# A recommendation tower on one core: orders written call by call, and a last quarter linked in four parts

## The chip, the cores and the metric

The kernel runs on one core of one Trainium2 chip. The metric is the device time of one execution in microseconds (us). The core has a matrix engine (PE, with its weight loads shown apart as PEld), a vector engine (DVE), a scalar engine (ACT), a general engine (POOL) and a queue engine (SP). Each takes its instructions in the order in which the program issues them, and they meet through semaphores.

## The reference, cut to what matters

For each of 512 samples, 26 table rows of 64 numbers are gathered, projected to 128 numbers, normalised, mixed over the 26 features into 32 vectors, and normalised again. With the normalised dense vector x they make 33 vectors, whose 528 inner products go through a 512-wide layer, a normalisation and three dense layers.

```python
x = layer_norm(dense_t @ Wd.T, gd, bd)
y = layer_norm(jnp.einsum('bnd,ed->bne', sparse_t, Ws), gs, bs)
y = jnp.einsum('bne,pn->bep', y, Wsi)
y = layer_norm(y, gsi, bsi)
y = jnp.swapaxes(y, 1, 2)
T = jnp.concatenate([x[:, None, :], y], axis=1)
Z = jnp.einsum('bnd,bmd->bnm', T, T)
Zflat = Z[:, TRIL_I, TRIL_J]
out = layer_norm(Zflat @ Wl.T, gl, bl)
...
h = jnp.concatenate([z, r_dense_t], axis=1)
h = jnp.maximum(h @ W_top1 + b_top1, 0.0)
h = jnp.maximum(h @ W_top2 + b_top2, 0.0)
y = h @ W_top3
```

Here `sparse_t` is the stack of gathered rows, and of `out` the first 384 columns are kept. All arithmetic is in 32-bit floats.

## The kernel before

The batch is cut into four quarters of 128 samples, and a quarter into units: four of 2 x 16 samples each in the first three quarters, and in the last three of 2 x 16 and two of 2 x 8, 17 in all. The gathered rows come in pairs of tiles of 128 x 64, 13 pairs a quarter; a unit takes them in strips of one or two pairs, 32 strips in all (0 to 31). POOL issues the 104 gathers one after another; `gathered[r]` tells when strip r is in SBUF.

A strip passes through `stage_t` (PE transposes each pair into bank `pT`), `copy_embT` (ACT), `stage_u` (PE multiplies with the Gram matrix of the centred projection), `product` and `sum1` (DVE: the sum of squares of each row), `root1` (ACT), `invert1` and `scale1` (DVE: the row times its reciprocal deviation, into `embs`). A unit then passes through `stage_m` (PE: mixing over features), `copy_m` (ACT), `stage_p` (PE: projection into `pA`), `affine2` (DVE), `square2` (ACT), `sum2` (DVE), `root2` (ACT), `invert2` and `norm2` (DVE, into `tx`), `stage_z` (PE: the inner products of one sample are a product of 32 rows by 34 columns; four samples lie on four strips of 32 rows of the PSUM bank `pZ`), `copy_cross` (ACT), and `permute` for 32 samples, called a part (PE: 16 products of 32 rows that bring samples onto columns), `copy_lower` (ACT) and `copy_upper` (DVE).

Once a quarter has its four parts, the link follows: `link` (PE: five products of 512 columns into `pL`), `link_means` (DVE: mean and variance), `root_link` (ACT), `link_norm` (DVE, into `zn`), `transpose_z` (PE), `copy_hz` (ACT: gain and shift), `top1_dense` and `top1` (PE: the dense features and the link's output times the first top weights, into `pW`), `relu1` (ACT), `top2` with its bias product (PE), `dot3` (DVE). In the last quarter the link to `dot3` are a `finish` of their own on each engine, after everything else, and its dense products use the banks `pM`, `pA` and `pT`.

The order on each engine is written by hand as one function `step(s)`, which runs over 20 steps with fixed lags: at step s it takes the strips of unit s, mixes unit s-1, normalises unit s-2 and crosses unit s-3; the links of quarters 0, 1 and 2 hang on the steps that begin 7 steps after the quarter's first. `keep_warm` adds products of zeros on PE, four at the start and nine of 512 columns in steps 2 to 6. SP loads the weights in a fixed order, held back by waits on some strips.

## Time and profile before

| | us |
|---|---|
| median of three runs (186.64 to 188.88) | 188.79 |
| the profiled execution | 188.32 |
| its span, first to last instruction | 186.5 |
| PE busy in the span | 162.6 |
| DVE busy | 128.8 |
| ACT busy | 79.0 |
| POOL busy | 105.1 |

The profiled execution's own time is 1.8 us more than its span. Busy time is a share over stages that have different limits: POOL works only while gathers are issued, and the last tenth of the span runs one thing after another. So the sums are made by stretches, from the timeline. A product of 32-bit floats shows in the trace as two matmul records, so "x8" is four products.

### The profile page before, as it was taken

To read this page: it belongs to the slowest core of one execution; us is meant where nothing else is said; L and a number is where in the kernel's file an instruction comes from. 1 tells how busy PE (TensorE), PEld (TensorE's weight loads), DVE (VectorE), ACT (ScalarE), POOL (GpSimd) and SP (SyncE) were. 2 spreads that over 40 slices of the span, in tenths; PEclk is the share of its full clock that TensorE was granted. 3 is DMA by queue.
4 is the path that set the end of the run, shared out by engine and by line. 5 is a ranking of instruction groups with operands and counts; after the bars stand their busy time and mean duration, and the time that the engine had idled before them with its cause. 6 is when DMAs were issued, how large, how long until landed. Compare 5 with 4: busy or idle time off the path is not lost.

```text
span 186.5 us, 5487 instructions
## 1 busy us (share of the span) xinstructions
PE 162.6 (87%) x2205; PEld 110.9 (59%) x2205; DVE 128.8 (69%) x292; ACT 79.0 (42%) x219; POOL 105.1 (56%) x108
## 2 busy tenths in 40 slices
PE   6834787898599996999999999999999997988594
PEld 3523545365337563649796574879757395773193
DVE  4872847899556898769888887999888486420502
ACT  3111144274315376717559271765827156410100
POOL 2777778877778777777877887777770000000000
PEclk9996579999789999999999999999999999999859
DMA  4664165511111111111111111111110000000000
GB/s 106 177 206 137 27 190 165 146 28 27 30 25 28 25 28 25 30 26 27 32 30 26 23 32 21 33 27 26 32 21 11 0 4 5 4 2 0 0 0 0
DMA packets 7954, 8.30 MB, mean 44 GB/s; under 512 B 3998, under 2 KB 4697, under 8 KB 7929
## 3 DMA queue, kind: packets, MB, share of 16 engines
q0 software_dynamic: 3328, 3.41, 9.0%
q1 hardware_dynamic: 4457, 4.49, 8.0%
q8 instruction: 17, 0.28, 0.6%
q14 instruction: 8, 0.07, 0.1%
q10 hardware_dynamic: 144, 0.05, 0.1%
HBM read 7.94 MB, written 0.00 MB: 43 GB/s over the span
## 4 chain that ended last, share of the span: by engine, by line
PE 41%; POOL 18%; issue 15%; DVE 14%; ACT 8%; DMA 2%; DVEq 0%; ACTq 0%
POOL emb L360 18%; PE pL L540 7%; PE pL L410 4%; DVE y L941 4%; PE pT L472 3%; PE pX L524 3%; PE pM L484 3%; PE pW L576 3%; ACT sq L717 3%; PE pL L538 2%; PE pZ L511 2%; ACT h L757 2%; PE pA L496 2%; DVE prod L904 2%; PE pW L564 2%
## 5 line engine op out<-in xcount | busy, mean ns | idle before, releaser
L360 POOL DMA_INDIRECT emb<-in_tables,rows_sb x104 | 104.9, 1008 | 34.4 <-issue 31.4
L472 PE MATMUL pT<-gram,embT 128*128 128x128 f32 x104 | 20.1, 309 | 4.7 <-ACT embT L698 4.3
L704 ACT ACTIVATE std<-ss,eps 128x4 f32<-128x4 f32 (+1 forms) x32 | 9.3, 292 | 33.3 <-DVE ss L912 33.2
L951 DVE TENSOR_REDUCE ss<-sq 128x32 f32<-128x1024 f32 (+1 forms) x17 | 19.7, 1156 | 5.4 <-ACT sq L717 5.4
L941 DVE SCALAR_TENSOR_TENSOR y<-pA,gs_sb,shift 128x1024 f32<-128x1024 f32 (+1 forms) x17 | 20.6, 1213 | 3.0 <-PE pA L496 3.0
L472 PEld LDWEIGHTS pT<-gram,embT 128*128 128x128 f32 x104 | 15.5, 201 | 11.4 <-ACT embT L698 7.8
L484 PE MATMUL pM<-mix_sb,embs 128*128 128x192 f32 (+4 forms) x130 | 21.7, 311 | 0.0
L463 PE MATMUL pT<-eye_sb,emb 128*128 128x128 f32 x52 | 12.9, 314 | 9.6 <-DMA emb<-in_tables,rows_sb 9.2
L484 PEld LDWEIGHTS pM<-mix_sb,embs 128*128 128x128 f32 x130 | 20.4, 200 | 0.0
L966 DVE TENSOR_TENSOR tx<-y,rstd 128x1024 f32<-128x1024 f32 (+1 forms) x17 | 19.8, 1162 | 0.6
L463 PEld LDWEIGHTS pT<-eye_sb,emb 128*128 128x128 f32 x52 | 6.4, 155 | 22.5 <-DMA emb<-in_tables,rows_sb 12.8
L904 DVE TENSOR_TENSOR prod<-pT,emb 128x256 f32<-128x256 f32 (+1 forms) x32 | 11.8, 368 | 10.5 <-PE pT L472 10.5
L717 ACT ACTIVATE sq<-y 128x1024 f32<-128x1024 f32 (+1 forms) x17 | 17.2, 1009 | 3.4 <-DVE y L941 3.3
L496 PE MATMUL pA<-m_sb,ws_sb 64*128 64x512 f32 (+1 forms) x68 | 18.3, 616 | 0.0
L698 ACT ACTIVATE embT<-pT 128x256 f32<-128x256 f32 (+1 forms) x32 | 10.9, 342 | 17.2 <-PE pT L463 17.1
L729 ACT ACTIVATE crossed<-pZ 128x272 f32<-128x272 f32 (+1 forms) x17 | 10.6, 622 | 10.0 <-PE pZ L511 10.0
L540 PE MATMUL pL<-wl_sb,pairsT 128*128 128x512 f32 x32 | 14.7, 592 | 0.0
L511 PE MATMUL pZ<-tx 128*32 128x34 f32 x1024 | 13.6, 199 | 1.2 <-DVE tx L966 1.2
L511 PEld LDWEIGHTS pZ<-tx 128*32 128x32 f32 x1024 | 11.3, 109 | 4.7 <-issue 2.5
L928 DVE TENSOR_TENSOR embs<-emb,rstd 128x256 f32<-128x256 f32 (+1 forms) x32 | 12.4, 389 | 1.1
L912 DVE TENSOR_REDUCE ss<-prod 128x4 f32<-128x256 f32 (+1 forms) x32 | 11.8, 370 | 1.3 <-DVE prod L904 0.2
L524 PE MATMUL pX<-crossed,eye_sb 128*32 128x64 f32 (+1 forms) x512 | 11.8, 231 | 0.6 <-ACT crossed L729 0.5
(110 smaller groups left out, 211.5 us busy)
## 6 DMA issues: line engine op xcount, KB each, us to landing
emb<-in_tables,rows_sb POOLq DMA_INDIRECT x104, 2.4
w_sb<-in_w SPq DMA_DIRECT2D x5, 256.0 KB
wl_sb<-in_wl SPq DMA_DIRECT2D x4, 256.0 KB, 4.1
dense_sb<-in_dense SPq DMA_DIRECT2D x1, 512.0 KB, 3.4
w_sb<-in_w SPq DMA_DIRECT2D x1, 512.0 KB
fold_sb<-in_fold SPq DMA_DIRECT2D x1, 256.0 KB
wsi_sb<-in_wsi SPq DMA_DIRECT2D x1, 208.0 KB, 2.4
wd_sb<-in_wd SPq DMA_DIRECT2D x1, 128.0 KB, 3.7
```

Of the source, the lines that this page charges most:

```text
L360: pool.indirect_dma_start(emb[:, q, pair, D_SPARSE * half:D_SPARSE * (half + 1)], None, tables[:, :], bass.IndirectOffsetOnAxis(rows_sb[:, ...
L463: mm = pe.transpose(pT[:, P * (k - lo):P * (k - lo + 1)], emb[:, UNITS[n].q, k, :], eye_sb[:, :])
L472: mm = pe.matmul(pT[:, 2 * P + P * k:2 * P + P * (k + 1)], embT[:, r % 2, P * k:P * (k + 1)], gram[:, :], start=True, stop=True)
L484: mm = pe.matmul(pM[:, PROJ * first:PROJ * (first + count)], embs[:, u.q % 2, t, :], mix_sb[:, col:col + count, :].rearrange("p b c -> p ( ...
L496: mm = pe.matmul(pA[:, 512 * half:512 * half + w], ws_sb[rows, :], m_sb[rows, n % 2, 0:w], start=True, stop=True)
L511: mm = pe.matmul(pZ[rows, at:at + CROSS], tx[:, first + i, 1:1 + PROJ], tx[:, first + i, :], start=True, stop=True)
L524: mm = pe.matmul(pX[PROJ * j:PROJ * (j + 1), PG * (PERM * b4 + lo):PG * (PERM * b4 + hi)], eye_sb[:, PROJ * b4:PROJ * (b4 + 1)], crossed[: ...
L540: mm = pe.matmul(pL[:, :], pairsT[:, q, k, :], wl_sb[:, k, :], start=False, stop=k == PAIR_TILES - 1)
L717: act.activation(sq2[:, n % 2, 0:w], y2[:, n % 2, 0:w], ACT.Square).then_inc(squared2, 1)
L941: dve.scalar_tensor_tensor(y2[:, n % 2, 0:2 * u.size].rearrange("e (h b) c -> e h (b c)", h=2), pA[:, :].rearrange("e (h w) -> e h w", h=2 ...
L951: dve.tensor_reduce(ss2[:, n % 2, 0:w], sq2[:, n % 2, 0:w], AX.X, ALU.add).then_inc(summed2, 1)
L966: dve.tensor_tensor(tx[:, first:first + w, 1:1 + PROJ], y2[:, n % 2, 0:w], rstd2[:, n % 2, 0:w, None].broadcast_to([E, w, PROJ]), ALU.mult ...
```

## The change

The function `step` and `finish` are gone; each engine's calls are written out one by one. The names of the calls are kept, and these are changed or new:

- `scale1` goes from DVE to ACT: a strip's one DVE instruction becomes one ACT instruction of 64 columns for each gathered tile, two or four a strip.
- The link weights are centred once (`shift_wl`, `scale_wl`, `scale_link`), so that the link's output has mean zero. `link_means` and `link_norm` become a square with its sum on ACT (`root_link`), `invert_link` (DVE) and `scale_z` (ACT).
- The dense part of the first top layer is made early: for quarters 0 to 2 by `first_dense` (eight products of 384 columns, kept in `dense1`), added by `sum_h1` (DVE) before `relu1`; the link's shift goes, with the dense part of the last quarter, through `dense_parts` (for each of four parts 20 products of 32 rows by 128 columns), kept by `keep_dense_parts`.
- The last quarter is linked by parts of 32 samples: `link_part`, `turn_u`, `top1_part`, `turn_h1`, `top2_part` on PE, with the work of a part on products of 32 rows that lie on four strips of rows; the deviation is summed by `sum_u` and multiplied in by `add_h1`, after the top layer's product.
- The bias of the second top layer is added on DVE (`dot3`, `dot_part`); samples within a quarter are numbered by parts; `norm2` is written as two instructions, `place_x` as four; `crossed` keeps two quarters; `idle_products` (256 columns of zeros) take the place of `keep_warm` after the start; five loads are added on SP and three moved ahead.

```diff
-        crossed = sb("crossed", [P, QUARTERS, CROSS, GROUPS])
+        crossed = sb("crossed", [P, 2, CROSS, GROUPS])
...
             sp.dma_start(upper_sb[:, :], upper).then_inc(upper_in, 16)
+            sp.dma_start(b1_sb[:, :], b1).then_inc(dense1_in, 16)
+            for k in range(KZ, KTOP):
+                sp.dma_start(w1_sb[:, k, :], w1[:, k, :]).then_inc(dense1_in, 16)
...
+            sp.dma_start(bl_rep[:, :, :], bl_cols).then_inc(top_in, 16)
+            sp.dma_start(b1_part[:, :], b1_parts).then_inc(top_in, 16)
...
-            sp.dma_start(b2_sb[:, :], b2).then_inc(top_in, 16)
+            sp.dma_start(b2_rep[:, :], b2.broadcast_to([P, H2])).then_inc(top_in, 16)
             sp.dma_start(w3_rep[:, :], w3.broadcast_to([P, H2])).then_inc(top_in, 16)
-            sp.wait_ge(pW_free, QUARTERS + 1)
+            sp.dma_start(same_sb[:, :], same).then_inc(top_in, 16)
+            sp.dma_start(b2_part[:, :], b2_parts).then_inc(top_in, 16)
+            sp.dma_start(w3_part[:, :], w3_parts).then_inc(top_in, 16)
+            sp.wait_ge(y_ready, QUARTERS)
...
+            def idle_products(units, products):
+
+                after(pe, m_ready, units)
+                for _ in range(products):
+                    pe.matmul(pM[:, 0:2 * P], zeros[:, 0:P], zeros[:, 0:2 * P], start=True, stop=True)
...
+            def first_dense(c):
+
+                if c == 0:
+                    pe.wait_ge(dense1_in, 16 * (1 + KD))
+                after(pe, dense1_ready, c)
+                for k in range(KD):
+                    mm = pe.matmul(pL[:, 0:LAST * QB], w1_sb[:, KZ + k, P * c:P * (c + 1)], dense_sb[:, k, 0:LAST * QB],
+                                   start=k == 0, stop=k == KD - 1)
+                mm.then_inc(dense1_made, 1)
+
...
+            def dense_parts(r):
+
                 pe.wait_ge(top_in, TOP_LOADS)
-                if q < LAST:
-                    pe.wait_ge(pW_free, q + 1)
-                for c in range(lo, hi):
-                    for k in range(KZ, KTOP):
-                        pe.matmul(top1_out(q, c), w1_sb[:, k, P * c:P * (c + 1)], dense_q(q, k - KZ),
-                                  start=k == KZ and (c == 0 or q == LAST), stop=False, skip_group_check=True)
+                pe.wait_ge(pW_free, 1)
+                for c in range(K1):
+                    cols = slice(P * c, P * (c + 1))
+                    for k in range(KTOP):
+                        lhsT = bl_rep[:, k, :] if k < KZ else dense_sb[:, k - KZ, LAST * QB + PB * r:LAST * QB + PB * (r + 1)]
+                        mm = pe.matmul(pW[PB * c:PB * (c + 1), P * r:P * (r + 1)], lhsT, w1_sb[:, k, cols],
+                                       start=k == 0, stop=k == KTOP - 1, skip_group_check=True)
+                mm.then_inc(dense_part_made, 1)
+
...
+            def link_part(r):
+
+                pe.wait_ge(hz_ready, LAST)
+                after(pe, u_rooted, r)
+                pe.wait_ge(upper_ready, PARTS * LAST + r + 1)
+                for k in (LANE_Q, *range(PAIR_TILES)):
+                    for j in range(PARTS):
+                        cols = slice(P * j, P * (j + 1))
+                        mm = pe.matmul(pL[PB * j:PB * (j + 1), 0:P], pairsT[:, LAST, k, PB * r:PB * (r + 1)],
+                                       wx[:, cols] if k == LANE_Q else wl_sb[:, k, cols],
+                                       start=k == LANE_Q, stop=k == PAIR_TILES - 1, skip_group_check=True)
+                mm.then_inc(part_linked, 1)
...
+            def sum_u(r):
+                pe.wait_ge(u_copied, r + 1)
+                pe.wait_ge(u_squared, r + 1)
+                pe.matmul(pL[:, P:P + 1], same_sb[:, :], uss[:, r:r + 1], start=True, stop=True).then_inc(u_summed, 1)
+
+            def turn_u(r):
+                pe.wait_ge(u_copied, r + 1)
+                pe.wait_ge(pW_free, QUARTERS + r)
+                pe.transpose(pW[:, 0:P], u_sb[:, :], eye_sb[:, :]).then_inc(u_turned, 1)
...
+            def top1_part(r):
+                pe.wait_ge(uT_ready, r + 1)
+                for k in range(KZ):
+                    for c in range(K1):
+                        mm = pe.matmul(pW[PB * c:PB * (c + 1), P:2 * P], uT[:, k, :], w1_sb[:, k, P * c:P * (c + 1)],
+                                       start=k == 0, stop=k == KZ - 1, skip_group_check=True)
+                mm.then_inc(part_top1, 1)
...
+            def turn_h1(r):
+                pe.wait_ge(h1_added, r + 1)
+                pe.transpose(pW[:, 2 * P:3 * P], h1_part[:, :], eye_sb[:, :]).then_inc(h1_turned, 1)
...
+            def top2_part(r):
+                pe.wait_ge(h1T_ready, r + 1)
+                width = H2 // PARTS
+                for k in range(K1):
+                    for j in range(PARTS):
+                        mm = pe.matmul(pW[PB * j:PB * (j + 1), 3 * P:3 * P + width], h1T[:, PB * k:PB * (k + 1)],
+                                       w2_sb[:, k, width * j:width * (j + 1)],
+                                       start=k == 0, stop=k == K1 - 1, skip_group_check=True)
+                mm.then_inc(part_top2, 1)
...
-            def top2_bias():
-                pe.matmul(pW[:, 0:H2], ones[0:1, :], b2_sb[:, :], start=True, stop=False)
...
+            stage_t(6)
+            stage_p(1)
+            stage_u(6)
+            dense_parts(0)
...
+            def scale1(r):
+                n, lo, hi = STRIPS[r]
+                q = UNITS[n].q
+                act.wait_ge(rstd1_ready, r + 1)
+                if q > 1:
+                    act.wait_ge(mixed, last_use(q - 2, hi - 1))
+                for k in range(lo, hi):
+                    for half in range(2):
+                        cols = slice(D_SPARSE * half, D_SPARSE * (half + 1))
+                        at = 2 * (k - lo) + half
+                        a = act.activation(embs[:, q % 2, k, cols], emb[:, q, k, cols], ACT.Copy,
+                                           scale=rstd1[:, r % 2, at:at + 1])
+                a.then_inc(scaled, 1)
...
-                act.wait_ge(link_mean, q + 1)
-                act.activation(wstd[:, :], wmv[:, 1:2], ACT.Sqrt, bias=eps[:, :]).then_inc(link_std, 1)
+                act.wait_ge(linked, q + 1)
+                act.activation(zn[:, :], pL[:, :], ACT.Square, accum_out=wss[:, :]).then_inc(link_squared, 1)
+                act.wait_ge(link_squared, q + 1)
+                act.activation(wstd[:, :], wss[:, :], ACT.Sqrt, bias=eps[:, :], scale=1.0 / MAXD).then_inc(link_std, 1)
+
+            def scale_z(q):
+                act.wait_ge(link_rstd, q + 1)
+                act.activation(zn[:, 0:DIMS_IN_USE], pL[:, 0:DIMS_IN_USE], ACT.Copy, scale=wrstd[:, :]).then_inc(z_ready, 1)
...
+                act.wait_ge(h1_summed, q + 1)
+                act.activation(h1[:, :, :], h1_sum[:, :, :], ACT.Relu).then_inc(h1_ready, 1)
...
+            def copy_u(r):
+                act.wait_ge(part_linked, r + 1)
+                after(act, u_turned, r)
+                act.activation(u_sb[:, :], pL[:, 0:P], ACT.Copy).then_inc(u_copied, 1)
+
+            def square_u(r):
+                act.wait_ge(part_linked, r + 1)
+                act.activation(usq[:, :], pL[:, 0:P], ACT.Square, accum_out=uss[:, r:r + 1]).then_inc(u_squared, 1)
+
+            def root_u(r):
+                act.wait_ge(u_summed, r + 1)
+                act.activation(ustd[:, r:r + 1], pL[:, P:P + 1], ACT.Sqrt, bias=eps[:, :],
+                               scale=1.0 / MAXD).then_inc(u_rooted, 1)
+
+            def place_u(r):
+                act.wait_ge(u_turned, r + 1)
+                after(act, part_top1, r)
+                for k in range(KZ):
+                    a = act.activation(uT[:, k, :], pW[:, PB * k:PB * (k + 1)], ACT.Copy, scale=gl_sb[:, k:k + 1])
+                a.then_inc(uT_ready, 1)
+
+            def relu_part(r):
+                act.wait_ge(h1_turned, r + 1)
+                after(act, part_top2, r)
+                act.activation(h1T[:, :], pW[:, 2 * P:3 * P], ACT.Relu).then_inc(h1T_ready, 1)
...
+            def shift_wl():
+                for k in range(PAIR_TILES):
+                    dve.wait_ge(wl_in[k], 16)
+                dve.tensor_reduce(wl_sum[:, :], wl_sb[:, :, :], AX.X, ALU.add).then_inc(wl_summed, 1)
+                dve.wait_ge(gg_ready, 1)
+                dve.wait_ge(wl_summed, 1)
+                dve.scalar_tensor_tensor(wl_shift[:, :], wl_sum[:, :], -1.0 / MAXD, gg[:, :], ALU.mult,
+                                         ALU.mult).then_inc(wl_shifted, 1)
...
-                dve.tensor_scalar(wx[:, :], pW[:, :], xscale_sb[:, :], None, ALU.mult).then_inc(pW_free, 1)
+                dve.tensor_reduce(wx_sum[:, :], pW[:, :], AX.X, ALU.add).then_inc(wx_steps, 1)
+                dve.wait_ge(wx_steps, 1)
+                dve.scalar_tensor_tensor(wx_shift[:, :], wx_sum[:, :], -1.0 / MAXD, xscale_sb[:, :], ALU.mult,
+                                         ALU.mult).then_inc(wx_steps, 1)
+                dve.wait_ge(wx_steps, 2)
+                dve.tensor_scalar(wx[:, :], pW[:, :], xscale_sb[:, :], wx_shift[:, :], ALU.mult,
+                                  ALU.add).then_inc(pW_free, 1)
...
+            def keep_dense_parts():
+                dve.wait_ge(dense_part_made, PARTS)
+                dve.tensor_tensor(dense_part[:, :, :], pW[:, :].rearrange("p (r d) -> p r d", r=PARTS),
+                                  b1_part[:, None, :].broadcast_to([P, PARTS, P]), ALU.add).then_inc(dense_part_ready, 1)
...
+            def sum_h1(q):
+                dve.wait_ge(top1_done, q + 1)
+                if q == 0:
+                    dve.wait_ge(dense1_ready, K1)
+                dve.tensor_tensor(h1_sum[:, :, :], pW[:, :].rearrange("p (c b) -> p c b", c=K1),
+                                  dense1[:, :, QB * q:QB * (q + 1)], ALU.add).then_inc(h1_summed, 1)
...
+                dve.tensor_tensor(h2_sum[:, :], pW[:, 0:H2], b2_rep[:, :], ALU.add).then_inc(pW_free, 1)
+                dve.wait_ge(pW_free, q + 2)
+                dve.scalar_tensor_tensor(h2[:, q % 2, :], h2_sum[:, :], 0.0, w3_rep[:, :], ALU.max, ALU.mult,
+                                         accum_out=y_all[:, q:q + 1]).then_inc(y_ready, 1)
...
+            def add_h1(r):
+                dve.wait_ge(part_top1, r + 1)
+                dve.wait_ge(u_inverted, r + 1)
+                after(dve, h1_turned, r)
+                dve.scalar_tensor_tensor(h1_part[:, :], pW[:, P:2 * P], urstd[:, r:r + 1], dense_part[:, r, :],
+                                         ALU.mult, ALU.add).then_inc(h1_added, 1)
```

On PE at strip 6 (`pT<-eye_sb,emb` is `stage_t`, `pT<-gram,embT` is `stage_u`, `pM` is `stage_m`, `pZ` is `stage_z`, `pA` is `stage_p`), the order before:

```order
L463 MATMUL pT<-eye_sb,emb 128x128 x2
L511 MATMUL pZ<-tx 32x34 x32
L472 MATMUL pT<-gram,embT 128x128 x2
L484 MATMUL pM<-mix_sb,embs 128x96
L484 MATMUL pM<-mix_sb,embs 128x192 x2
```

and after:

```order
L490 MATMUL pT<-eye_sb,emb 128x128 x2
L523 MATMUL pA<-m_sb,ws_sb 128x512 x2
L499 MATMUL pT<-gram,embT 128x128 x2
L597 MATMUL pW<-w_sb,bl_rep 32x128 x3
L597 MATMUL pW<-w_sb,dense_sb 32x128 x2
```

The last two rows come four times, once for each strip of 32 rows (one `dense_parts`), ahead of the transposes of strip 7; the other three `dense_parts` stand likewise in front of strips 8, 9 and 10, the second at the end of strip 7's calls.

On PE behind the last `permute`, the order before (a whole quarter's `link`, bias, `transpose_z` and `top1`):

```order
L538 MATMUL pL<-wx,pairsT 128x512
L540 MATMUL pL<-wl_sb,pairsT 128x512 x4
L570 MATMUL pW<-b_sb,ones 128x256
L548 MATMUL pZ<-eye_sb,zn 128x128
L548 MATMUL pL<-eye_sb,zn 128x128 x2
L643 MATMUL pM<-hz,w_sb 128x128
L643 MATMUL pA<-hz,w_sb 128x128 x2
```

and after:

```order
L628 MATMUL pW<-w_sb,uT 32x128 x12
L634 MATMUL pW<-eye_sb,h_part 128x128
L609 MATMUL pL<-wx,pairsT 32x128 x4
L609 MATMUL pL<-wl_sb,pairsT 32x128 x16
L641 MATMUL pW<-w_sb,h1T 32x64 x16
L622 MATMUL pW<-eye_sb,u_sb 128x128
L617 MATMUL pL<-uss,same_sb 128x1
```

The first two and the fifth row are the third part's; the fourth part's link stands between them, and its turn, `top1_part`, turn and `top2_part` follow. Parts one and two are linked earlier, among the stages of the last units.

On ACT in the second quarter (`embT` is `copy_embT`, `crossed` is `copy_cross`, `sq` is `square2`, `std` is `root1` or `root2`, `m_sb` is `copy_m`), the order before:

```order
L698 ACTIVATE embT<-pT 128x256
L729 ACTIVATE crossed<-pZ 128x8x34
L717 ACTIVATE sq<-y 128x1024
L704 ACTIVATE std<-ss,eps 128x4
L711 ACTIVATE m_sb<-pM 128x512
```

and after:

```order
L961 ACTIVATE std<-ss,eps 128x2
L974 ACTIVATE embs<-emb,rstd 128x64 x6
L988 ACTIVATE sq<-y 128x1024
L955 ACTIVATE embT<-pT 128x256
L1002 ACTIVATE crossed<-pZ 128x8x34
L982 ACTIVATE m_sb<-pM 128x512
```

The six instructions that write `embs` (`scale1` of two strips) stood on DVE before; on ACT they now stand ahead of the next strip's `copy_embT`.

## Rows read from the trace of the kernel before

**Rows 1.** The page's first part: busy us (share of the span) xinstructions

```profile
PE 162.6 (87%) x2205; PEld 110.9 (59%) x2205; DVE 128.8 (69%) x292; ACT 79.0 (42%) x219; POOL 105.1 (56%) x108
```

**Rows 2.** The chain that ended last, pieces in time order: start us, us, what

```profile
46.80 2.50 DMA emb<-in_tables,rows_sb
49.35 0.69 PE pT L463 x2
```

**Rows 3.** Timeline, POOL's last gather: start us, us, engine, line, what

```profile
138.75 0.94 POOL L360 DMA_INDIRECT emb<-in_tables,rows_sb  x1 [0.30 <-issue]
```

**Rows 4.** Timeline, PE at units 14 to 16: start us, us, line, what

```profile
139.50 0.44 PE L463 MATMUL pT<-eye_sb,emb 128*128 128x128 f32 x2
...
139.86 0.77 PE L511 MATMUL pZ<-tx 128*32 128x34 f32 x64
...
140.56 0.71 PE L472 MATMUL pT<-gram,embT 128*128 128x128 f32 x4
...
141.11 1.26 PE L484 MATMUL pM<-mix_sb,embs 128*128 128x96 f32 x8
...
142.30 0.71 PE L524 MATMUL pX<-crossed,eye_sb 128*32 128x72 f32 x32
...
142.94 1.13 PE L538 MATMUL pL<-wx,pairsT 128*128 128x512 f32 x2
...
147.43 1.13 PE L496 MATMUL pA<-m_sb,ws_sb 64*128 64x512 f32 x4
...
148.49 0.33 PE L463 MATMUL pT<-eye_sb,emb 128*128 128x128 f32 x1
```

**Rows 5.** Groups by line and shape: busy us, mean ns | idle us before

```profile
L564 PE MATMUL pW<-hz,w_sb 128*128 128x128 f32 x72 | 9.2, 279 | 0.0
...
L410 PE MATMUL pL<-zeros 128*128 128x512 f32 x18 | 9.6, 656 | 0.0
...
L557 PE MATMUL pW<-dense_sb,w_sb 128*128 128x128 f32 x48 | 6.2, 275 | 0.0
L576 PE MATMUL pW<-w_sb,h 128*128 128x256 f32 x24 | 6.0, 392 | 0.0
```

**Rows 6.** Timeline, PE's transposes of strips 6 and 9

```profile
36.01 0.44 PE L463 MATMUL pT<-eye_sb,emb 128*128 128x128 f32 x2 [0.54 <-DMA emb<-in_tables,rows_sb]
...
49.35 0.69 PE L463 MATMUL pT<-eye_sb,emb 128*128 128x128 f32 x2 [2.27 <-DMA emb<-in_tables,rows_sb]
```

**Rows 7.** The page's second part, GB/s in 40 slices of 4.66 us

```profile
GB/s 106 177 206 137 27 190 165 146 28 27 30 25 28 25 28 25 30 26 27 32 30 26 23 32 21 33 27 26 32 21 11 0 4 5 4 2 0 0 0 0
```

**Rows 8.** Groups by line and shape, scaling on DVE and copies on ACT

```profile
L928 DVE TENSOR_TENSOR embs<-emb,rstd 128x256 f32<-128x256 f32 x20 | 8.5, 426 | 0.7
...
L736 ACT ACTIVATE pairsT<-pX 128x128 f32<-128x128 f32 x16 | 4.2, 260 | 1.4 <-PE pX L524 1.4
...
L738 ACT ACTIVATE pairsT<-pX 32x32 f32<-32x32 f32 x16 | 2.7, 170 | 0.0
```

**Rows 9.** Two stretches: us, busy PE, PEld, DVE, ACT, POOL; clock, DMA share, GB/s

```profile
120.00:130.00 10.00, 10.00 (x160) 8.58 (x161) 9.05 (x18) 6.37 (x20) 7.56 (x9) 1.00 0.14 30
170.00:180.00 10.00, 7.76 (x26) 4.86 (x25) 2.45 (x6) 0.75 (x2) 0.00 (x0) 0.77 0.00 0
```

**Rows 10.** Timeline of the end, behind the last permute

```profile
166.98 0.71 PE L524 MATMUL pX<-crossed,eye_sb 128*32 128x72 f32 x32 [0.53 <-ACT crossed L729]
...
168.78 1.10 PE L538 MATMUL pL<-wx,pairsT 128*128 128x512 f32 x2 [1.09 <-DVE pairsT L975]
...
173.35 0.70 DVE L982 BATCH_NORM_STATS2 wstat<-pL 128x6 f32<-128x512 f32 x1 [4.71 <-PE pL L540]
...
177.07 0.80 PE L643 MATMUL pM<-hz,w_sb 128*128 128x128 f32 x2 [0.55 <-ACT hz L798]
...
184.68 0.35 SPq L403 DMA_DIRECT2D out_y<-y_all  x1
```

1024 lines of the change are left out of this document (765 added, 259 removed).

## Prediction

> **What bounds the kernel now.** The page's first part comes first [rows 1]: PE is busy for 87% of the span, POOL for 56%, and neither share says which of them sets the end. The chain that ended last does, by stretches. Up to 46.80 us it is one gather behind the other; its last step on a gather ends when PE takes up strip 9 at 49.35 [rows 2]. From there it runs through PE, DVE and ACT and never comes back to a gather. A gather lands about 2.5 us after its instruction starts [rows 2], and the last one starts at 138.75 [rows 3]: strip 31 is there at about 141.25. PE takes it up at 148.49 [rows 4], 7.2 us late. So there are three stretches: gathers up to 49.35; then 99.1 us up to 148.49; then a tail of 38.0 us to the end of the span.
>
> Is PE the limit of the middle one? The timeline prices each step from one start to the next [rows 4]: transposes of two pairs 0.36, `stage_z` 0.70, `stage_u` 0.55 (so 0.455 for transposes and `stage_u` of one pair), `stage_m` 1.19, `permute` 0.64, `link` 4.49, `stage_p` 1.06. The groups by shape give for one quarter `top1` 9.2/3 = 3.1, the dense part 6.2/3 = 2.1, `top2` 6.0/3 = 2.0, and for one of nine idle products 1.07 [rows 5]; the bias is one more product of 256 columns, 2.0/4 = 0.5, and `transpose_z` three transposes at 0.18. From strip 9 to strip 31 stand: 36 pairs 16.4, 11 `stage_m` 13.1, 12 `stage_p` 12.7, 11 `stage_z` 7.7, 12 `permute` 7.7, 3 `link` 13.5, 2 `transpose_z` 1.1, 2 dense 4.2, 2 `top1` 6.2, 2 `top2` with bias 5.0, 7 idle products 7.5, and two products for the link constants 1.8. That is 96.9 of 99.1 us. PE sets this stretch; 2.2 us are waits.
>
> **The change, part by part.** Gathers are as before, so strip 31 can't be taken up before 141.25.
>
> *The way to strip 9.* The first `dense_parts` stands behind `stage_u` of strip 6. Strip 6 is taken up at 36.01 [rows 6]; transposes 0.36, `stage_p` 1.06, `stage_u` 0.55 make 38.0. It also waits for the top weights: the loads fall off between 37.3 us and the slice before [rows 7], and some 0.26 MB are added at rates of 146 to 190 GB/s there, up to 1.8 us, against 0.5 MB that now go ahead in the empty slice at 19 to 23 us. I keep 38.0. `first_dense` and the centring lie earlier, where PE waits for gathers; they cost nothing, and up to 2 us if `dense_parts` starts late.
>
> The price of one `dense_parts` (20 products of 32 rows by 128 columns) decides most. The top bound is 128 columns one behind the other, 6.2/24 = 0.26 each [rows 5]: 5.2 us. The low bound is `permute`, 16 products of 32 rows by 68 columns on average in 0.64 us, 0.59 ns a column [rows 4]: 1.5 us. That is over three times as fast, because neighbours go to four different strips of rows. In `dense_parts` five products in a row go to the same strip, and only at three places does a neighbour go to another; so the row of products one behind the other is the nearer one. What waits on a busy strip may still let the next strip's first ones past, so I take 3.5, not 5.2, and keep 1.5 to 5.2.
>
> [...]
>
> Up to strip 9 the new order has, behind 38.0, three `dense_parts` (10.5) and 7.25 us of old steps (transposes 0.2 and 0.36, `stage_u` 0.3 and 0.55, two `stage_m` 2.4, two `stage_p` 2.1, one `permute` 0.64, one `stage_z` 0.7): strip 9 at 55.8, 6.4 us later than now.
>
> *From strip 9 to 31.* 36 pairs 16.4, 11 `stage_m` 13.1, 11 `stage_p` 11.7, 11 `stage_z` 7.7, 11 `permute` 7.0, 3 `link` 13.5, 3 `transpose_z` 1.6, 3 `top1` 9.3, 2 `top2` without bias 4.0, four idle products of half the width 2.1: 86.4. With the fourth `dense_parts` 89.9. So against now the bias, two dense parts and wide idle products go (about 12 us), while the third quarter's `transpose_z` and `top1` come in from the tail.
>
> Waits: `scale1` goes to ACT. One of its instructions has 64 columns, between copies of 32 columns, 2.7/16 = 0.17, and of 128, 4.2/16 = 0.26 [rows 8]: 26 of them make 4.4 to 6.8 us a quarter, where DVE spent 0.43 for two pairs [rows 8]. ACT is busy 6.4 of 10 us in mid-kernel, DVE 9.05 [rows 9]; a quarter now takes some 33 us, so ACT goes to about 8 of 10 (6.4, and 5.6 in 33 us more); DVE gives up some 3.1 us a quarter for the scaling and gets about one back (`norm2` in two, `place_x` in four, `sum_h1` for the link's statistics, the bias), which lies beside PE's work. The wait that two buffers of `crossed` add is on a quarter long permuted, and costs nothing. The Trainium skill ("ScalarE: Activation LUTs", section ACT is a hardware spline evaluator) has 186 ns plus 0.833 a column and 93 more for a scale from memory, less 93 where they run back to back, which is 0.24 here, inside those bounds. ACT takes its queue in order: behind a `scale1` that waits for `invert1` stand the next strip's `copy_embT` and a `copy_m`, for which PE waits. I take 3.0 us of waits for 2.2 (0 to 9). Strip 31 is taken up at 55.8 + 89.9 + 3.0 = 148.7, as late as now: what the early dense part gives back later it costs first.
>
> *The tail.* Before, 148.49 to the end of the last `permute` is 19.2 us, and from there 18.8 [rows 10]: link until 173.35, normalisation and turn until 177.07, top layers until 184.68, output 1.8. In that stretch PE's granted clock is 0.77 on average [rows 9], partly at the lower level.
> After, PE has up to the last `permute`: 4 `permute` 2.6, one `stage_u` 0.3, `top2` 2.0, three `link_part` (20 products, 1.5 each by `permute`'s rate, whose order they share) 4.5, `stage_z` 2.1, five turns 0.9, `stage_m` 1.2 and `stage_p` 1.1 for two half units, two `top1_part` 1.8, two `top2_part` 1.2, three sums 0.3: 18.0, with 1.5 for waits 19.5. Behind it: `top1_part` 0.9, adding 0.3, turn 0.2, the fourth `link_part` 1.5, `top2_part` 0.6, square and copy 0.5, turn 0.2, three scaled copies 0.5, `top1_part` 0.9, adding 0.3, turn 0.2, `relu_part` 0.3, `top2_part` 0.6, bias and dot 0.5, sum and copy 0.2: 7.7. Some 15 handovers at an estimated 0.1 (the 1.1 us between the last `permute` and the link hold three copies on ACT, one on DVE and three handovers [rows 10]) make it 9.2. With the output's 1.8 the tail is 30.5 against 38.0: the gain is the last chain, with a quarter of the samples in it. It is 27.5 if ACT's copies overlap well, 33 if PE falls to the lower clock.
>
> *The sum.* 148.7 + 30.5 = 179.2 us of span against 186.5. The profiled execution is 1.8 over its span and 188.32 in all, 0.5 under the median of the runs; 179.2 + 1.8 = 181.0 us.
>
> **The rivals.** *Products on one strip don't hold up the others* (chance 0.27): `dense_parts` costs 1.5; strip 9 comes at 38.0 + 7.25 + 4.5 = 49.8, no later than now. The sum then reaches strip 31 at 49.8 + 86.4 + 1.5 + 3.0 = 140.7, before it has landed; PE takes it some 2 us behind the landing, at 143.2, and the end is 173.7 + 1.8 = 175.5. For it: `permute` shows free running on four strips. Against it: no row has a run of five.
> *ACT becomes the bound* (0.06): two pairs' scaling is about 1.0 us on ACT, right ahead of `copy_embT`. If 0.55 of it stands in PE's way at each of the 22 strips from 9 to 30, that is 12 us: 193.0, slower than now. It decides where ACT's additions exceed its free 3.6 of 10 us; by the sum they take about 2. DVE, at 9.05 of 10, holds PE up for little now, which speaks against it.
> *The parts don't overlap* (0.12): the last quarter's parts wait in line for `norm2`, `copy_cross` and ACT, the tail stays at 38, and the end is 148.7 + 38 + 1.8 = 188.5. For it: ACT has 20 new short instructions there; against it, the parts 0 to 2 need nothing of the last unit.
>
> **How the numbers follow.** The forecast has 0.55, with 177 to 186 as its own range: `dense_parts` at 2.5 to 5.2, waits 0 to 6. Low is the first rival less a us, 174.5; high 187.0 leaves out slower (0.06), most of the third rival and the first's low half. Faster by over 2% (under 185.0; less than 2% is about what a measurement of this kernel can't tell from no change): 0.55 + 0.27 = 0.82; within 2%: 0.12; slower: 0.06.
>
> **What would show it.** One `dense_parts` (line 597) from start to next start: 3.5, against 1.5. Strip 9's transposes at 55.8 and strip 31's at 148.7, against 49.8 and 143.2; PE waits for DMA after 50 us only under the rival. ACT's waits for DVE in front of `copy_embT`. From the last `permute` to the output 9.2 us against 17.0. I am wrong if PE isn't the one that the middle stretch waits for.

## The result, and the profile after

The changed kernel takes 181.87 us (median of 4 runs, 181.53 to 182.75) where the kernel before takes 188.60 beside it (186.64 to 188.88). The ratio is 0.9672, with a 95% interval of 0.9597 to 0.9746: faster by 3.3%. All ratios here are against the kernel before, timed beside each kernel, and leave out executions over 1.5% longer than the quickest of their kernel, so they are not the quotients of the medians. The execution that was profiled took 182.07 us, 1.8 of it outside its span of 180.3.

The page's first part of the changed kernel answers to [rows 1] (busy us, share of the span, instructions):

```profile
PE 167.0 (93%) x2678; PEld 119.6 (66%) x2678; DVE 120.2 (67%) x302; ACT 110.6 (61%) x355; POOL 103.0 (57%) x108
```

PE is busy 4.4 us longer in a span that is 6.2 us shorter. ACT has taken 31.6 us of work; DVE has given up 8.6 only, since centring, the parts and smaller pieces of old steps came to it. Neither share says where the time was won. The three stretches of the prediction do: up to strip 9, up to strip 31, and the tail.

**The first stretch.** The timeline of PE in the changed kernel, from strip 6 to strip 9 (start us, us, line, operation, tiles, count; in brackets the idle time before it and what ended it), answers to [rows 6]:

```profile
37.72 0.44 PE L490 MATMUL pT<-eye_sb,emb 128*128 128x128 f32 x2 [0.76 <-DMA emb<-in_tables,rows_sb]
...
39.47 0.71 PE L499 MATMUL pT<-gram,embT 128*128 128x128 f32 x4 [0.24 <-ACT embT L955]
40.11 0.84 PE L597 MATMUL pW<-w_sb,bl_rep 128*32 128x128 f32 x6
40.78 0.27 PE L597 MATMUL pW<-w_sb,dense_sb 128*32 128x128 f32 x1
40.79 0.30 PE L597 MATMUL pW<-w_sb,bl_rep 128*32 128x128 f32 x1
40.90 0.27 PE L597 MATMUL pW<-w_sb,dense_sb 128*32 128x128 f32 x1
40.92 0.27 PE L597 MATMUL pW<-w_sb,bl_rep 128*32 128x128 f32 x1
...
43.37 0.33 PE L490 MATMUL pT<-eye_sb,emb 128*128 128x128 f32 x1
...
56.89 0.44 PE L490 MATMUL pT<-eye_sb,emb 128*128 128x128 f32 x2
```

Three things are to be seen. Strip 6 comes 1.7 us later than in [rows 6], and PE waits for its gather; `stage_u` waits 0.24 us for ACT as well. So the first `dense_parts` starts at 40.11; it stands right behind `stage_u`, so the top weights were there. From 40.11 to 43.37 one `dense_parts` takes 3.26 us, and the next from 46.65 to 49.91 the same (the expectations below have it as 3.27). And the rows with count 1 show how: `dense_sb` gives the last two tiles of the contraction on one strip of 32 output rows, `bl_rep` the first three on the next, and their records alternate (40.78 and 40.79, 40.90 and 40.92). So the end of one strip's run lies beside the start of the next one's, while on one strip a record starts 0.11 us after the one ahead of it.

**The middle.** POOL's last gather in the changed kernel stands two us ahead of [rows 3]; it would let PE take strip 31 at about 139.2:

```profile
136.72 0.94 POOL L374 DMA_INDIRECT emb<-in_tables,rows_sb  x1 [0.30 <-issue]
```

**The tail.** PE takes strip 31 at 150.38, 11 us behind its landing and 1.9 later than in [rows 4]. The timeline of the changed kernel from there, which answers to [rows 10]: strip 31, the last `permute`, the link of the last part (L609), its `top2_part` (L641), the sum, the output:

```profile
150.38 0.33 PE L490 MATMUL pT<-eye_sb,emb 128*128 128x128 f32 x1
...
168.88 0.71 PE L551 MATMUL pX<-crossed,eye_sb 128*32 128x72 f32 x32
...
171.09 0.43 PE L609 MATMUL pL<-wx,pairsT 128*32 128x128 f32 x8
171.34 1.06 PE L609 MATMUL pL<-wl_sb,pairsT 128*32 128x128 f32 x32
172.21 0.63 PE L641 MATMUL pW<-w_sb,h1T 128*32 128x64 f32 x32
...
176.35 0.65 PE L641 MATMUL pW<-w_sb,h1T 128*32 128x64 f32 x32 [0.37 <-ACT h1T L1066]
177.61 0.59 PE L649 MATMUL pL<-y_part,same_sb 128*128 128x4 f32 x2 [0.61 <-DVE h_part L1542]
```

The last `permute` ends at about 169.6, 19.2 us behind strip 31; before it was 19.2 as well. From there the output starts 8.8 us later, at 178.43; in [rows 10] it is 17.0 us. That difference, 8.2 us, is the whole gain of the tail, and it has two parts. In the kernel before PE is slowed in that chain; its windows (length, busy PE, clock, DMA):

```profile
173.00:176.00 3.00, 1.31 (x5) 0.90 0.00 0
176.00:179.00 3.00, 2.45 (x12) 0.50 0.00 0
179.00:182.00 3.00, 3.00 (x16) 0.50 0.00 0
```

PE has been waiting for DVE and ACT there (1.31 of 3 us busy), and from 176 to 182 us the granted clock is at its lower level, 0.50. The last quarter's first top layer runs in it: 177.07 to 182.29, 5.2 us, where [rows 5] gives 9.2/3 = 3.1 for a quarter. So by estimate 2.1 of the 8.2 us are the clock, and some 6 the shorter chain; run 9 below, a whole quarter at full clock, bears this out. The windows of the changed kernel (the stretch; its length; busy time of PE, PEld, DVE, ACT, POOL; clock; DMA) answer to [rows 9]:

```profile
120.00:130.00 10.00, 9.39 (x173) 7.23 (x171) 8.69 (x17) 7.10 (x22) 7.87 (x8) 1.00 0.14 30
150.00:160.00 10.00, 9.74 (x241) 7.72 (x241) 7.99 (x20) 7.25 (x29) 0.00 (x0) 1.00 0.02 4
160.00:170.00 10.00, 9.14 (x391) 7.82 (x379) 6.35 (x21) 6.96 (x28) 0.00 (x0) 1.00 0.03 6
170.00:180.00 10.00, 5.30 (x145) 3.88 (x135) 2.14 (x11) 2.07 (x11) 0.00 (x0) 0.85 0.01 2
```

With the parts PE is 9.1 to 9.7 of 10 us busy in the tail up to 170 us and the clock stays at 1.00 there; it falls at about 177 us, when only the sum and the output are left (the 0.85 of the last row). The group of the scaling on ACT, on the page of the changed kernel (busy us, mean ns; idle before):

```profile
L974 ACT ACTIVATE embs<-emb,rstd 128x64 f32<-128x64 f32 x104 | 27.5, 336 | 3.1 <-DVE rstd L1457 2.7
```

### The profile page after: what moved, and what is told of

The parts are those of the page before. It is cut to its first block, busy times and chain, and to the rows that moved or that the text cites. A ratio compares the mean times of both kernels' runs of the same rounds, so it can differ in the third digit from the quotient of the medians.

```text
span 180.3 us, 6629 instructions
## 1 busy us (share of the span) xinstructions
PE 167.0 (93%) x2678; PEld 119.6 (66%) x2678; DVE 120.2 (67%) x302; ACT 110.6 (61%) x355; POOL 103.0 (57%) x108
## 4 chain that ended last, share of the span: by engine, by line
PE 62%; ACT 19%; DVE 10%; issue 7%; ACTq 0%; DVEq 0%
PE pM L511 9%; PE pA L523 7%; PE pW L597 7%; ACT embs L974 7%; PE pZ L538 5%; PE pW L657 5%; PE pT L499 4%; PE pX L551 4%; PE pX L431 3%; PE pL L585 3%; ACT sq L988 3%; PE pT L490 3%; ACT crossed L1002 2%; DVE ss L1477 2%; PE pL L609 2%
## 5 line engine op out<-in xcount | busy, mean ns | idle before, releaser
L374 POOL DMA_INDIRECT emb<-in_tables,rows_sb x104 | 102.8, 989 | 34.4 <-issue 31.4
L974 ACT ACTIVATE embs<-emb,rstd 128x64 f32<-128x64 f32 x104 | 27.5, 336 | 3.1 <-DVE rstd L1457 2.7
L511 PEld LDWEIGHTS pM<-mix_sb,embs 128*128 128x128 f32 x130 | 19.2, 191 | 3.4 <-ACT embs L974 3.1
L1493 DVE TENSOR_TENSOR tx<-y,rstd 128x512 f32<-128x512 f32 (+1 forms) x34 | 20.8, 654 | 0.3
L499 PEld LDWEIGHTS pT<-gram,embT 128*128 128x128 f32 x104 | 14.6, 190 | 9.4 <-ACT embT L955 7.3
L499 PE MATMUL pT<-gram,embT 128*128 128x128 f32 x104 | 18.6, 292 | 1.0 <-ACT embT L955 0.7
L538 PE MATMUL pZ<-tx 128*32 128x34 f32 x1024 | 14.3, 199 | 0.6 <-issue 0.5
L538 PEld LDWEIGHTS pZ<-tx 128*32 128x32 f32 x1024 | 12.1, 109 | 3.9 <-issue 1.7
L982 ACT ACTIVATE m_sb<-pM 128x512 f32<-128x512 f32 (+1 forms) x17 | 9.7, 571 | 5.3 <-PE pM L511 5.1
L490 PE MATMUL pT<-eye_sb,emb 128*128 128x128 f32 x52 | 11.6, 285 | 0.9 <-DMA emb<-in_tables,rows_sb 0.8
```

The costliest lines, as they stand in the source:

```text
L374: pool.indirect_dma_start(emb[:, q, pair, D_SPARSE * half:D_SPARSE * (half + 1)], None, tables[:, :], bass.IndirectOffsetOnAxis(rows_sb[:, ...
L490: mm = pe.transpose(pT[:, P * (k - lo):P * (k - lo + 1)], emb[:, UNITS[n].q, k, :], eye_sb[:, :])
L499: mm = pe.matmul(pT[:, 2 * P + P * k:2 * P + P * (k + 1)], embT[:, r % 2, P * k:P * (k + 1)], gram[:, :], start=True, stop=True)
L511: mm = pe.matmul(pM[:, PROJ * first:PROJ * (first + count)], embs[:, u.q % 2, t, :], mix_sb[:, col:col + count, :].rearrange("p b c -> p ( ...
L538: mm = pe.matmul(pZ[rows, at:at + CROSS], tx[:, first + i, 1:1 + PROJ], tx[:, first + i, :], start=True, stop=True)
L974: a = act.activation(embs[:, q % 2, k, cols], emb[:, q, k, cols], ACT.Copy, scale=rstd1[:, r % 2, at:at + 1])
```

## The experiments

The theory after the result: the tail gained what the prediction says, `dense_parts` costs 3.26 us four times over because five products in a row go to one strip of 32 output rows, and the scaling moved to ACT hides there. The rivals: `dense_parts` is dear for another reason or hidden anyway; ACT holds the kernel up; the tail's gain isn't the parts'. All kernels below start from the changed one. Times are medians of 4 runs or more. Runs 1, 2, 4 and 8 were timed together, then 3, 5 and 9, then 6 and 7, each set on another chip. Every ratio is against the kernel before, which scatters from 184.57 to 191.50 us over these sets, more than the kernels compared here do; where time and ratio say different things, both are given.

**1. The strips in turn.** Only the loops of `dense_parts` are exchanged, so that neighbours go to four different strips.

```
-                for c in range(K1):
-                    cols = slice(P * c, P * (c + 1))
-                    for k in range(KTOP):
+                for k in range(KTOP):
+                    for c in range(K1):
+                        cols = slice(P * c, P * (c + 1))
```

> The changed kernel with the two loops of dense_parts exchanged, so that neighbouring products go to the four strips of 32 rows in turn; nothing else moves. Theory (PE works off a backlog that the four dense_parts make): one dense_parts takes 1.2 to 1.5 us instead of 3.27, strip 9 is taken up at about 51 instead of 56.9, strip 31 at 142 to 144 instead of 150.4, just behind its landing, the tail stays at 30: 174 to 176 us. Rival (the pace is set by ACT and the written order, the backlog fills up again whatever dense_parts costs): strip 31 at 148 or later, 179.5 to 182 us.

It takes 175.34 us (175.28 to 175.42), ratio 0.9431 (0.9353 to 0.9509): 6.5 us under the changed kernel, by the two ratios about 4.5, and their intervals don't touch. Its timeline of PE: one `dense_parts`, then strips 9 and 31:

```profile
39.95 0.86 PE L597 MATMUL pW<-w_sb,bl_rep 128*32 128x128 f32 x24
40.63 0.62 PE L597 MATMUL pW<-w_sb,dense_sb 128*32 128x128 f32 x16
41.25 0.30 PE L490 MATMUL pT<-eye_sb,emb 128*128 128x128 f32 x1
...
51.17 0.44 PE L490 MATMUL pT<-eye_sb,emb 128*128 128x128 f32 x2
...
143.00 0.33 PE L490 MATMUL pT<-eye_sb,emb 128*128 128x128 f32 x1
```

The same 20 products now take 1.30 us (and 1.23 the next time, 44.87 to 46.10). Strip 9 comes 5.7 us earlier, and strip 31 7.4, with the fourth `dense_parts` between the two. PE is busy 88.0 of the 91.8 us between them, so nothing of the gain is lost on the way. The tail is as long as it was (30.5 against 29.9). This is the first rival of the prediction, 175.5, brought about by the order alone.

**2. No `dense_parts`.** The four calls are dropped, and `dense_part` is filled with zeros.

```
-            dense_parts(0)
...
-                dve.tensor_tensor(dense_part[:, :, :], pW[:, :].rearrange("p (r d) -> p r d", r=PARTS),
-                                  b1_part[:, None, :].broadcast_to([P, PARTS, P]), ALU.add).then_inc(dense_part_ready, 1)
+                dve.memset(dense_part[:, :, :], 0.0).then_inc(dense_part_ready, 1)
```

> The changed kernel with the four dense_parts left out and zeros in their place (the last quarter's dense features and shift are missing from its result). Theory: with 13 us less on PE the landing of strip 31 is the limit, so it ends within 1.5 us of the kernel with the loops exchanged, at 173 to 176 us; PE waits for gathers after 50 us. Rival (ACT and the written order set the pace): 178 us or more, as with the loops exchanged. Third: if products in turn still cost PE much, this one is faster than the exchanged loops by over 3 us.

174.96 us (174.09 to 177.40), ratio 0.9374 (0.9265 to 0.9482); strip 9 at 50.27, strip 31 at 142.25. In the changed kernel the four `dense_parts` are 13.0 us of work (4 times 3.26). Without them strip 31 comes 8.1 us earlier and the end 6.9, so about half of that work cost nothing. Against run 1 the difference is within the measurement. In turn they are as good as free. The time is as the theory has it, but its reason is shown only in part: after 50 us PE waits for a gather once, for 0.7 us, and it takes strip 31 about 2.8 us behind its landing (the last gather starts at 136.96).

**3. Two in a row.** A look-ahead past a busy strip, which the alternating records show, makes a second test: how many products may stand on one strip before PE loses time?

```
-                for c in range(K1):
+                for ks in ((0, 1), (2, 3), (4,)):
+                    for c in range(K1):
...
-                    for k in range(KTOP):
+                        for k in ks:
```

> Each dense_parts takes its 20 products in three blocks of the contraction (two tiles, two tiles, one), and in a block two products in a row on each strip of rows, then two on the next, where the changed kernel takes five in a row and the version in turn takes one (3.27 us and 1.23 us for the 20 products). Theory A, a product that waits for its strip lets about two later products past: with two in a row no strip waits long, one dense_parts takes 1.2 to 1.6 us, strip 9 is taken up at 51.0 to 52.6 and the time is 175 to 176.5 us. Theory B, a product that waits holds up all that stand behind it: at each change of strip one product overlaps and one waits, some 12 steps of 0.16 to 0.2 us, so 1.9 to 2.4 us each, strip 9 at 53 to 55 and 177 to 179 us.

174.86 us (174.16 to 175.35), ratio 0.9424 (0.9356 to 0.9492), a little under the time of theory A, and the timeline of that kernel has one `dense_parts` at 1.27 us, inside its 1.2 to 1.6:

```profile
40.36 0.90 PE L598 MATMUL pW<-w_sb,bl_rep 128*32 128x128 f32 x24
41.04 0.66 PE L598 MATMUL pW<-w_sb,dense_sb 128*32 128x128 f32 x16
41.63 0.33 PE L490 MATMUL pT<-eye_sb,emb 128*128 128x128 f32 x1
```

Theory A holds: pairs run as fast as single ones, and five in a row cost. Three and four in a row were not tried.

The Trainium skill ("TensorEngine Tiling (Array Packing)", section Performance Considerations) gives a factor of 4 for a stationary side of 32 columns, and names no order of the products. With one or two in a row the trace agrees (20 products in 1.23 to 1.30 us, where the row of full width in [rows 5] gives 5.2), with five it doesn't: 3.26 us.

**4. Scaling back on DVE.** `scale1` is the old one, one instruction on DVE behind each `invert1`.

```
@@ on ACT @@
-            scale1(0)
@@ on DVE @@
             invert1(0)
+            scale1(0)
...
```

> The changed kernel with scale1 back on DVE, one instruction right behind each invert1, and gone from ACT. Theory (PE's backlog sets the end, ACT's scaling costs some waits of PE): PE's waits between strips 9 and 31 stay at 2 to 5 us and the time at 180 to 184 us. Rival (the scaling on ACT holds PE up): faster than the changed kernel by 2 us or more, under 180. Second rival (DVE becomes the bound again): over 185 us.

179.80 us (178.79 to 180.67), ratio 0.9685 (0.9586 to 0.9784), strip 31 at 147.60. In medians the move to ACT costs 2.1 us; measured against the kernel before in each set the two ratios can't be told apart. The result lies on the line between the theory and the rival: the time is just what the rival asks (under 180, 2.1 us faster), and PE's waits between strips 9 and 31 are what the theory asks (2.8 us, against 3.3 in the changed kernel). Of those 3.3 us the scaling itself holds PE up for 0.7, once (us in total, times, longest):

```profile
PE pM L511 <- ACT embs L974: 0.7, 1, 0.7
```

The strips say where the two differ in their profiles: strip 9 at 55.59 against 56.89, strip 16 at 83.90 against 86.00, strip 31 at 147.60 against 150.38. Half of it is there at strip 9, and strip 6, for whose gather PE waits in both, was taken up at 36.56 against 37.72. The other 1.5 us come between strips 9 and 31 (92.0 against 93.5 us). The profiled execution of this run, 178.79, is its quickest, 1.0 us under its median, so part of the distance may be the execution's.

**5. In turn, and scaling on DVE.** Runs 1 and 4 together.

> Two edits of the changed kernel together: dense_parts in turn over the four strips of rows (175.34 us alone) and scale1 back on DVE behind each invert1 (179.80 us alone, against 181.87). Theory A, both lie on PE's way to strip 31: strip 31 is taken up at 139.7 to 142, nearer to the landing of the last gather (its instruction starts at 135 to 137, it lands 2.5 us later), and the time is 172 to 174.6 us. Theory B, with PE faster DVE is what the middle stretch waits for (130 us busy before it gets any shorter): PE waits for DVE over 4 us between strips 9 and 31, and the time is 175 to 178 us.

173.88 us (173.83 to 175.28), ratio 0.9399 (0.9323 to 0.9476); strip 9 at 49.35, strip 31 at 142.50. By its time theory A holds, but strip 31 is only 0.5 us ahead of run 1 and half a us outside what A has: of the 1.8 us at strip 9 the middle gives back 1.3. There PE waits for gathers and for DVE's `product`, which run 1 does not; waits for DVE come to 1.7 us, not to theory B's 4:

```profile
PE pT L490 <- DMA emb<-in_tables,rows_sb: 1.5, 2, 1.1
PE pT L490 <- DVE prod L1395: 1.5, 2, 1.2
```

The intervals of this run and run 1 overlap.

**6 and 7. Which scaling.** In the profiles one gather stands out, the one that starts at 17.4 to 17.8 us. With the scaling on DVE it takes 0.95 us in run 4 and 1.11 in run 5, in the changed kernel 1.71, and all later gathers are pushed back with it. The timeline of POOL, run 4's kernel and then the changed one:

```profile
17.47 0.95 POOL L374 DMA_INDIRECT emb<-in_tables,rows_sb  x1 [0.30 <-issue]
```

```profile
17.73 1.71 POOL L374 DMA_INDIRECT emb<-in_tables,rows_sb  x1 [0.30 <-issue]
```

So run 6 puts strip 0's scaling alone on DVE (the one that runs on ACT at 17.94), and run 7 that of strips 0 to 7; both with `dense_parts` in turn.

```
@@ on ACT @@
-            scale1(0)
@@ in ACT's scale1 @@
+                act.wait_ge(scaled, 1)
@@ on DVE @@
             invert1(0)
+            scale1(0)
```

> dense_parts in turn, and scale1 of strip 0 alone on DVE behind invert1(0); the other strips are scaled on ACT. In all seven kernels with scaling on ACT the gather that starts at 17.4 to 17.7 us takes 1.71 to 2.41 us beside ACT's first scaling (17.94 to 18.99 us in the changed kernel), and the 24th gather starts at 33.35 to 34.09; in the two with scaling on DVE it takes 0.95 and 1.11 us, and the 24th starts at 32.50 and 32.68. Theory A, ACT's first scaling stretches that gather: now it takes at most 1.15 us, the 24th starts at 32.5 to 32.9, strip 6 is taken up at 36.2 to 37.0 instead of 37.88, and the time is 173.9 to 175.0 us (175.34 in turn alone). Theory B, something else does, the weights that are loaded beside it or chance: the gather stays at 1.6 us or more, strip 6 at 37.4 to 38.0, and the time at 174.9 to 175.6 us.

> dense_parts in turn, and scale1 of strips 0 to 7, the first quarter, on DVE, the rest on ACT. Theory A, scaling on ACT costs time only where PE waits for gathers, ahead of strip 9, and from there on ACT has room for it: strip 9 is taken up at 49.3 to 50.2 as with all of it on DVE (49.35), strip 31 at 141.5 to 142.6, and the time is 173.5 to 174.6 us. Theory B, ACT's scaling holds PE up in the middle too: strip 9 early, but strip 31 at 142.7 or later and the time 174.8 to 175.6 us.

(The kernels with scaling on ACT were six by then, not seven.) Run 6: 174.79 us (174.06 to 175.31), ratio 0.9358 (0.9204 to 0.9512). Run 7: 174.05 us (173.68 to 174.32), ratio 0.9315 (0.9177 to 0.9452). The gather in question, run 6 and then run 7:

```profile
17.83 1.52 POOL L374 DMA_INDIRECT emb<-in_tables,rows_sb  x1 [0.30 <-issue]
```

```profile
17.47 1.11 POOL L374 DMA_INDIRECT emb<-in_tables,rows_sb  x1 [0.30 <-issue]
```

Run 6's theory A falls: without ACT's first scaling beside it the gather is still long, the 24th gather starts at 33.52 and strip 6 is taken up at 37.48, as theory B has it. Only the time, 174.79, lies in A's range, 0.1 us below B's, and the gather's 1.52 us are just short of B's 1.6. In run 7 it is short, the 24th gather starts at 32.69, strip 9 is taken up at 50.13 and strip 31 at 142.55, and these two and the time are as theory A has it. From strip 9 to 31 the kernels need 91.8 us (run 1), 92.2 (6), 92.4 (7) and 93.2 (5): the more is scaled on ACT, the shorter. So with `dense_parts` in turn the scaling on ACT costs nothing in the middle; what it costs is ahead of strip 9, up to 1.8 us, beside gathers that come later. With five in a row run 4 has it the other way round, 1.5 us longer in the middle with the scaling on ACT; what makes up those 1.5 us is not settled. Nor is what in the scaling draws out that gather, and with these few profiles it may in part be a matter of the single execution.

**8. The last quarter whole.** The last quarter's link and top layers as for the others, the dense part of all four quarters made early by `first_dense`, in products of 512 columns; no parts, no `dense_parts`.

```
-            link_part(0)
...
-            sum_y()
+            link(3, -1, 4)
+            transpose_z(3)
+            top1(3, 0, 4)
+            top2(3)
...
-                                  pL[:, 0:LAST * QB], w1_sb[:, KZ + k, P * c:P * (c + 1)], dense_sb[:, k, 0:LAST * QB],
+                                  pL[:, :], w1_sb[:, KZ + k, P * c:P * (c + 1)], dense_sb[:, k, :],
```

> The changed kernel with the last quarter linked as a whole, as quarters 0 to 2 are: link, root_link, scale_z, transpose_z, copy_hz, top1, sum_h1, relu1, top2, dot3 behind the last permute; the dense part of all four quarters by first_dense (512 columns), no dense_parts and no part functions. Theory: without dense_parts strip 31 is taken up at 142 to 144; PE's work up to the last permute shrinks by 8.5 us, waits for the last unit's chain take part of it (13 us in all), and the chain behind it is 16 to 18 us instead of 9: 175 to 179 us, which is faster than the changed kernel, though slower than the exchanged loops by 1 to 4. Rival (parts are worth the whole 7.5 us of the tail): 181 us or more.

186.14 us (184.69 to 187.10, 10 runs), ratio 1.0008 (0.9960 to 1.0057): my figure missed by 7 us and the rival holds. Strip 31 is taken up at 143.51, as expected, but the tail is 41.6 us. The windows of that kernel, PE alone (length, busy PE, clock, DMA), show why:

```profile
149.00:152.00 3.00, 2.14 (x42) 1.00 0.00 0
152.00:155.00 3.00, 2.04 (x70) 0.76 0.04 8
155.00:158.00 3.00, 2.02 (x66) 0.50 0.00 0
158.00:161.00 3.00, 0.68 (x32) 0.50 0.00 0
161.00:164.00 3.00, 1.91 (x33) 0.50 0.03 5
164.00:167.00 3.00, 3.00 (x5) 0.50 0.00 0
167.00:170.00 3.00, 2.76 (x7) 0.96 0.00 0
```

PE waits for the last units' chain through DVE and ACT, and at 152 to 155 us the granted clock falls to its lower level. The link then starts at that level: 163.28 to 169.77, 6.5 us against 4.49 in [rows 4]. In the changed kernel the parts fill those waits. The profiled execution, 187.10, is the longest of the ten.

**9. The same with products in the waits.** Run 8 with 19 products on zeros (the expectation says 20) in the places where PE waits behind strip 31.

```
+            fill(1, 256)
             stage_z(13)
...
             stage_z(15)
+            fill(4, 256)
             stage_z(16)
+            fill(1, 128)
             permute(15)
+            fill(2, 256)
             link(3, -1, 4)
+            fill(3, 256)
             transpose_z(3)
...
```

> The last quarter whole, as in the run without parts (186.14 us, tail 41.6 us, granted clock at the lower level from 153 to 167 us), with products on zeros, 128 or 256 columns, written into the places where PE waits behind strip 31 (20 products in all, at most as long as the wait that they stand in). Theory A, the lower clock made that tail long: the granted clock stays at 1.00 from 150 to 170 us, the link costs 4.5 us again instead of 6.5, permute 0.7 instead of 1.19, the tail is 36 to 38 us and the time 180.5 to 183 us. Theory B, the tail is the last unit's chain through DVE and ACT and the products only stand in its way: 185 us or more.

182.43 us (181.92 to 185.05), ratio 0.9831 (0.9744 to 0.9918). The windows of that kernel:

```profile
150.00:160.00 10.00, 8.64 (x206) 5.97 (x195) 6.92 (x16) 5.65 (x18) 0.00 (x0) 1.00 0.01 2
160.00:170.00 10.00, 9.05 (x60) 5.13 (x59) 0.46 (x2) 3.22 (x11) 0.00 (x0) 1.00 0.01 2
170.00:180.00 10.00, 5.80 (x36) 4.79 (x36) 1.55 (x4) 0.77 (x2) 0.00 (x0) 1.00 0.01 0
```

Its link, which starts at 161.95, is back to 4.4 us:

```profile
161.95 1.10 PE L551 MATMUL pL<-wx,pairsT 128*128 128x512 f32 x2
162.89 3.60 PE L553 MATMUL pL<-wl_sb,pairsT 128*128 128x512 f32 x8
...
168.40 0.55 PE L561 MATMUL pL<-eye_sb,zn 128*128 128x128 f32 x3 [0.62 <-ACT zn L931]
```

Theory A holds: the clock is 1.00 throughout and the tail 36.4 us (strip 31 at 143.88). So against the parts (run 1, strip 31 at 143.00, tail 30.5) the whole quarter's 41.6 us are 11.1 us longer in the profiles: 5.2 us of lower clock, and 5.9 of a longer chain, in which the products on zeros may have a share. By medians the clock is worth 3.7 us (186.14 to 182.43), by the ratios 3.3.

## Why the prediction was right

**The sum.** 181.0 us were predicted and 181.87 measured; the span 179.2 against 180.3. Of the three stretches none is off by more than 1.2 us; the first two took 1.1 and 0.6 us more than predicted and the tail 0.6 less, so the errors cancel in part.

**To strip 9:** 55.8 predicted, 56.89 measured. The first `dense_parts` starts 2.1 us late (40.11 for 38.0), 1.7 of it because strip 6 lands later than in [rows 6], and not because of the weights. Three `dense_parts` took 9.8 for 10.5, the old steps 7.0 for 7.25. The price of one, 3.5 between 1.5 and 5.2, was the term that decided, and 3.26 was measured. The reasoning held as well: each strip's run is made one behind the other, and what waits on a busy strip still lets the next strip's first ones past. That it came so close is in part luck, for no row fixed 3.5 between its bounds: on one strip a product takes 0.22 us (two records at 0.11) and not the 0.26 of full width, which makes 4.4 of the 5.2, and the overlap at the three changes of strip takes off about 1.2, where the prediction let it take 1.7. Runs 1 and 3 show that it is the run of five that costs and not the product: 3.26, 1.27 and 1.30 us for five, two and one in a row.

**From strip 9 to 31:** 92.9 predicted, 93.5 measured. PE sets this stretch, as the prediction says: it is busy 90.2 of the 93.5 us, and none of its waits there is for a gather; run 1 brings strip 9 up by 5.7 us and the end by 6.5. "as late as now: what the early dense part gives back later it costs first" is what the trace shows, 150.38 against 148.49.

**The scaling on ACT.** The bounds of 0.17 and 0.26 us hold: four in a row, at 0.34 each, took 1.05 us from the first start to the last end, so 0.24 from one to the next ((1.05 - 0.34)/3). "I take 3.0 us of waits" fits the 3.3 us that PE is idle from strip 9 to 31, 2.4 of them waits for ACT. The second rival's mechanism, ACT's scaling in PE's way at every strip for 12 us, is not there: the scaling holds PE up for 0.7 us, and with `dense_parts` in turn the stretch is no shorter with it on DVE (runs 1, 5, 6 and 7). What the prediction had at nothing is a cost ahead of strip 9 of up to 1.8 us: it says "Gathers are as before", and with the early scaling on ACT one of them takes longer and the ones behind it come later, for a reason that stays open.

**The tail:** 30.5 predicted, 29.9 measured, and in its two halves 19.5 against 19.2 and 9.2 against 8.8. A `link_part` takes 1.12 us, not 1.5 (171.09 to 172.21). The gain, 8.2 us against [rows 10], was put down to the last chain with a quarter of the samples in it. That is some 6 us of it; the other 2.1 are the lower clock in which the kernel before runs the last quarter's first top layer, which the prediction names and gives no price. Runs 8 and 9 show the same two halves: with the last quarter whole, 5.0 us are saved ahead of strip 31 (143.51 against 148.49) and 3.6 lost again in the tail (41.6 against 38.0), and with PE's waits filled the clock gives back 5.2 (3.7 by medians), while 5.9 stay. So parts that fill PE's waits are worth about as much as parts that shorten the chain.

**The first rival** is refuted for the order as written by the 3.26 us; its price of 1.5 holds with the loops exchanged, 175.34 for its 175.5. **The third**, parts that wait in line, is refuted by the tail of 29.9 us, in which the last `permute` ends 19.2 us behind strip 31, as it did before.

The quickest kernels are those with `dense_parts` in turn or in pairs; by medians the one with the scaling on DVE (173.88 us) and the one with the first quarter of it there (174.05). Among these the intervals don't decide.

## What to carry to other kernels

When products fill strips of 32 output rows, write the loops so that no more than two neighbours go to the same strip; the exchange of two loops was worth 6.5 us here (by the ratios 4.5), about as much as the rest of the change. Cutting the last stage into parts shortens the chain behind the last input, and gives PE work while it would wait for that chain; count both, since behind the waits of run 8 the clock was low as well. Work that is put early, where PE seems to wait, has to be cheap enough for those waits: here 13.0 us of it went in, and 6.9 came out at the end.
